# Row maxima of the attention scores over two score banks in one instruction

### What is the reference?

```python
# x, ctx: 16 sequences of 128 tokens, width 256; 32 query heads of 8, 8 key groups of 4 heads
q = layernorm(x) @ Wq.T;  k = ctx @ Wk.T;  v = ctx @ Wv.T
attn = softmax(q k / sqrt(8))          # per head, 128 x 128 scores
x = x + (attn @ v) @ Wfc.T + bfc
# feed-forward: 4 of 16 experts per token (router softmax, top 4) and a shared part
xt = layernorm(x)
g = silu(xt @ we1) * (xt @ we3) * cw   # per expert, cw = 0 where not chosen
x = x + silu(xt @ ws1) * (xt @ ws3) @ ws2 / 5 + 4/5 * sum(g @ we2)
```

### What was edited?

The two banks psS0 and psS1 become one tile psS of two banks. TensorE writes both with two products behind one wait and signals once; VectorE reads both in one reduction of 1024 columns to 8 maxima per partition and signals once. The next pair of products waits until that reduction has read both banks. The places of the products and reductions in the two engines' orders change with it: one pair in the place of two or three groups, and in TensorE's order the transposed products 1 and 2 (`scores_T`) stand ahead of pairs 2 and 3.

```diff
-        psST0, psST1, psO, psM, psS0, psS1 = banks([
+        psST0, psST1, psO, psM, psS = banks([
             ("psST0", [P, 2 * GH * S]), ("psST1", [P, 2 * GH * S]), ("psO", [P, HEADS // 2, VW]), ("psM", [P, 2 * D]),
-            ("psS0", [P, GH * S]), ("psS1", [P, GH * S])])
-        psS, psST = [psS0, psS1], [psST0, psST1]
+            ("psS", [P, 2, GH * S])])
+        psST = [psST0, psST1]
...
-            def maximum(b, g, slot):
-                dve.wait_ge(s_psum, GROUPS * b + g + 1)
-                if g == 0:
+            def maxima(b, pair, slot):
+
+                half, j = pair // HALVES, 2 * (pair % HALVES)
+                dve.wait_ge(s_psum, PAIRS * b + pair + 1)
+                if pair == 0:
                     wait(dve, maxT_psum, b - STACKS + 2)
-                dve.tensor_reduce(mx[slot][:, :, g // GH, g % GH], psS[g % 2][:].rearrange("p (q t) -> p q t", q=QUADS),
-                                  AX, ALU.max).then_inc(max_made, 1)
+                dve.tensor_reduce(mx[slot][:, :, half, j:j + 2].rearrange("p q j -> p j q"),
+                                  psS[:].rearrange("p j (q t) -> p j q t", q=QUADS), AX, ALU.max).then_inc(max_made, 1)
...
             def dve_batch(b, slot, turn):
                 one_on, two_on = ((slot + i) % STACKS for i in (1, 2))
                 if exists(b + 1):
-                    maximum(b + 1, 3, one_on)
+                    maxima(b + 1, 1, one_on)
                 if exists(b - 1):
                     combine(b - 1, 0)
                 if exists(b + 1):
-                    for g in (4, 5, 6, 7):
-                        maximum(b + 1, g, one_on)
+                    maxima(b + 1, 2, one_on)
+                    maxima(b + 1, 3, one_on)
                 if exists(b + 2):
                     wait(dve, st_psum, PAIRS * (b - 1))
                     block_keys(b + 2, two_on)
@@ -759,15 +756,11 @@
                 if exists(b - 1):
                     combine(b - 1, 1)
                 if exists(b + 2):
-                    for g in (0, 1):
-                        maximum(b + 2, g, two_on)
-                if exists(b + 2):
-                    maximum(b + 2, 2, two_on)
+                    maxima(b + 2, 0, two_on)
...
-            def scores(b, g, slot, turn):
-
-                if g == 0:
+            def scores(b, pair, slot, turn):
+
+                if pair == 0:
                     pe.wait_ge(stack_in[slot], 16 * (turn + 1))
                     pe.wait_ge(ks_made, b + 1)
                     pe.wait_ge(ks_other_made, b + 1)
                     if known(b) and b == 0:
                         pe.wait_ge(ks_ready, STACKS)
-                wait(pe, max_made, GROUPS * b + g - 1)
-                mm(psS[g % 2][:], qs[slot][0:ROWS, g * S:(g + 1) * S], ks[slot][0:ROWS, :, g // GH, :],
-                   start=True, stop=True).then_inc(s_psum, 1)
+                wait(pe, max_made, PAIRS * b + pair)
+                for i in range(2):
+                    g = 2 * pair + i
+                    ins = mm(psS[:, i, :], qs[slot][0:ROWS, g * S:(g + 1) * S], ks[slot][0:ROWS, :, g // GH, :],
+                             start=True, stop=True)
+                ins.then_inc(s_psum, 1)
 
             def maxima_T(b, slot):
-                pe.wait_ge(max_made, GROUPS * (b + 1))
+                pe.wait_ge(max_made, PAIRS * (b + 1))
...
                 one_on, two_on = slot_after(slot, turn, 1), slot_after(slot, turn, 2)
                 scores_T(b, 0, slot, turn)
                 if exists(b + 1):
-                    scores(b + 1, 3, *one_on)
+                    scores(b + 1, 1, *one_on)
                 if exists(b - 1):
                     values(b - 1, 1)
                 if exists(b - 2):
                     project(b - 2)
+                scores_T(b, 1, slot, turn)
                 if exists(b + 1):
-                    scores(b + 1, 4, *one_on)
-                    scores(b + 1, 5, *one_on)
-                scores_T(b, 1, slot, turn)
+                    scores(b + 1, 2, *one_on)
                 if exists(b - 1):
                     values(b - 1, 2)
+                scores_T(b, 2, slot, turn)
                 if exists(b + 1):
-                    scores(b + 1, 6, *one_on)
-                    scores(b + 1, 7, *one_on)
-                scores_T(b, 2, slot, turn)
+                    scores(b + 1, 3, *one_on)
                 if exists(b - 1):
                     values(b - 1, 3)
                 if exists(b + 1):
@@ -1084,15 +1077,11 @@
                 scores_T(b, 3, slot, turn)
                 if exists(b + 2):
                     scores(b + 2, 0, *two_on)
-                    scores(b + 2, 1, *two_on)
                 values(b, 0)
                 if exists(b - 1):
                     transpose_O(b - 1)
-                if exists(b + 2):
-                    scores(b + 2, 2, *two_on)
-
-            for g in range(3):
-                scores(1, g, 1, 0)
+
+            scores(1, 0, 1, 0)
```

More of the change, by code:

```diff
@@ L630, in max_row @@
                 dve.tensor_copy(mrow[slot][:], psM[0:HEADS, 0:P]).then_inc(row_made, 1)
-            def first_maxima(i):
-                for g in (2 * i, 2 * i + 1):
-                    maximum(0, g, 0)
             dve.memset(V3[:, :, :, 3 * HD:3 * HD + 1], 1.0)
@@ L681, in maxima_in @@
                 if c == NC - 1:
-                    first_maxima(i)
+                    maxima(0, i, 0)
             stats_x(0)
@@ L761, in dve_batch @@
                 if exists(b + 2):
-                    for g in (0, 1):
-                        maximum(b + 2, g, two_on)
-                if exists(b + 2):
-                    maximum(b + 2, 2, two_on)
+                    maxima(b + 2, 0, two_on)
                 if exists(b - 2):
                     x1_stats(b - 2)
-            for g in range(3):
-                maximum(1, g, 1)
+            maxima(1, 0, 1)
             dve.wait_ge(bias_added, NC)
@@ L962, in scores_in @@
                 if c == NC - 1:
-                    for g in (2 * i, 2 * i + 1):
-                        scores(0, g, 0, 0)
+                    scores(0, i, 0, 0)
             def queries(c, half):
```

### What does the profiler show before the change?

One profiled execution on the slowest core, in us unless ns is written; L12 is line 12 of the kernel. 1 busy time (PEld: TensorE's weight loads), 2 busy tenths in 40 slices (PEclk: granted clock), 3 DMA queues, 4 the chain that ended last, 5 costly groups with the idle time before them and its releaser, 6 DMA issues.

```text
span 670.3 us, 9551 instructions
## 1 busy us (share of the span) xinstructions
PE 569.8 (85%) x3104; PEld 424.9 (63%) x3104; DVE 414.0 (62%) x762; ACT 294.9 (44%) x434; POOL 205.1 (31%) x128
## 2 busy tenths in 40 slices
PE   5977344788778878878898899999999999999996
PEld 3443133555455545556677678888888888888884
DVE  4777333877888888778849664444544555444553
ACT  2543144666756766593653333332223223333231
POOL 8544034755676676670445310000000000000000
PEclk9978655777777777796998899999999999999999
DMA  8447221110011000000253452122211222112210
GB/s 295 117 146 179 102 102 51 48 28 25 24 43 30 24 25 24 2 2 1 71 168 102 114 94 59 37 67 68 65 48 46 63 63 63 47 47 63 63 47 31
DMA packets 34073, 45.17 MB, mean 67 GB/s; under 512 B 2624, under 2 KB 20416, under 8 KB 34048
## 3 DMA queue, kind: packets, MB, share of 16 engines
q1 hardware_dynamic: 31632, 36.46, 19.1%
q0 software_dynamic: 1600, 7.87, 3.9%
q10 hardware_dynamic: 816, 0.52, 0.3%
HBM read 36.06 MB, written 8.52 MB: 67 GB/s over the span
## 4 chain that ended last, share of the span: by engine, by line
PE 61%; DVE 13%; DMA 10%; issue 7%; SPq 5%; ACT 1%; POOL 1%; DVEq 0%; ACTq 0%; POOLq 0%
PE psY L1165 15%; PE psH L1145 14%; PE psG L1145 14%; DMA q_scratch<-qhl 7%; PE psS L944 5%; PE psM L1058 4%; SPq L288 4%; PE psST L1025 4%; DVE mx L624 2%; DVE glo L791 2%; POOL plo L586 1%; DVE O L728 1%; DMA shares<-share_scratch 1%; DMA xres<-in_x 1%; PE psO L1043 1%
## 5 line engine op out<-in xcount | busy, mean ns | idle before, releaser
L586 POOL TENSOR_TENSOR plo<-p,phi 128x1024 f16<-128x1024 f32 x63 | 134.7, 2158 | 99.5 <-ACT p L439 96.0
L624 DVE TENSOR_REDUCE mx<-psS 128x4 f32<-128x512 f32 x128 | 83.8, 686 | 55.6 <-PE psS L944 55.5
L460 ACT ACTIVATE ghi<-h 128x512 fp32r<-128x512 f32 x80 | 50.4, 630 | 138.5 <-DVE h L786 112.5
L1165 PE MATMUL psY<-ghi,W 128*128 128x512 f32 x320 | 101.6, 399 | 5.5 <-DVE glo L791 5.4
L1145 PE MATMUL psH<-x2hi,W 128*128 (+1 forms) x320 | 100.2, 395 | 0.0
L1145 PE MATMUL psG<-x2hi,W 128*128 (+1 forms) x320 | 98.5, 389 | 0.0
L437 ACT ACTIVATE phi<-psST 128x1024 f16<-128x1024 f32 x64 | 66.2, 1034 | 63.6 <-PE psST L1025 63.2
L783 DVE TENSOR_TENSOR h<-h,psG 128x512 f32<-128x512 f32 x64 | 44.0, 687 | 80.4 <-PE psG L1145 73.7
L791 DVE TENSOR_TENSOR glo<-h,ghi 128x512 fp32r<-128x512 f32 x80 | 61.8, 773 | 47.3 <-ACT ghi L460 47.1
L944 PE MATMUL psS<-ks,qs 96*128 96x512 f32 x128 | 68.4, 599 | 25.6 <-DVE ks L663 20.0
L455 ACT ACTIVATE h<-psH 128x512 f32<-128x512 f32 x80 | 47.8, 597 | 79.2 <-PE psH L1145 56.3
(11 more groups left out here) (141 smaller groups left out, 748.5 us busy)
## 6 DMA issues: line engine op xcount, KB each, us to landing
shares<-share_scratch SPq DMA_DIRECT2D x64, 256.0 KB, 3.2
raw<-in_W POOLq DMA_DIRECT2D x20, 384.0 KB, 3.6
q_scratch<-qhl SPq DMA_DIRECT2D x24, 256.0 KB
qs<-q_scratch SPq DMA_DIRECT2D x16, 384.0 KB, 4.0
cT<-in_ctxT SPq DMA_DIRECT2D x4, 512.0 KB, 11.5
xres<-in_x SPq DMA_DIRECT2D x4, 512.0 KB, 10.9
out<-xres SPq DMA_DIRECT2D x4, 512.0 KB, 3.0
wq<-in_WqT ACTq DMA_DIRECT2D x1, 256.0 KB, 10.5
```

The lines of the kernel that those rows point to most:

```text
L460: act.activation(ghi[u % GR][:], h[u % 2][:], ACT.Copy).then_inc(ghi_made, 1)
L586: pool.tensor_tensor(plo[r][:], p32[r][:], phi[r][:], ALU.subtract).then_inc(plo_made, 1)
L624: dve.tensor_reduce(mx[slot][:, :, g // GH, g % GH], psS[g % 2][:].rearrange("p (q t) -> p q t", q=QUADS), AX, ALU.max).then_inc(max_made, 1)
L1165: ins = mm(psY[m][:], Wu[u][:, wp, at:at + P], gs[u % GR][:], start=u == 0 and i == 0, stop=u == UNITS - 1 and i == 2)
```

### How long did it take before?

| | before |
|---|---|
| device time, median of 3 | 669.96 us (668.77 to 672.22) |
| span of the profiled execution | 670.3 us |
| TensorE busy | 569.8 us (85%) |
| VectorE busy | 414.0 us (62%) |
| ScalarE busy | 294.9 us (44%) |
| GpSimd busy | 205.1 us (31%) |
| reductions mx<-psS | 128 of 686 ns, 83.8 us in all; idle before them 55.6 us, nearly all for psS |
| products psS<-ks,qs | 128, mean 599 ns |
| plo on GpSimd | 63 of 2158 ns |

### What was predicted before the run?

The prediction took the order of hand-overs between TensorE and VectorE to set attention's lap, neither engine being full. A loss of 1.4 to 2 us over about fourteen laps, less overlap, made +20 us: 690 us, range 675 to 702.

### What happened to the run time?

Slower: a run takes 3.3% more time than it did.

The changed kernel takes 691.20 us (median of 4 runs, 690.47 to 692.10), the kernel before 671.09 us (668.77 to 673.21): a ratio of 1.033, 95% interval 1.028 to 1.038. It is slower by about 20 us.

What follows compares the result with a forecast made beforehand.

Steps and rivals of the forecast that it cites:

- One reduction saves one fixed cost: In attention, a reduction of 1024 columns saves an estimated 0.1 us; four a batch save at most 0.4 us.
- Pair 3's product must wait for pair 2's reduction: The lap's last part becomes product, read 1.2, product 0.71, read 1.2 us, with hand-overs of about 0.1.
- The last reduction ends 1.4 us later in each lap: Pair 2's reduction starts near 231.5 instead of 230.25 us; pair 3's ends near 234.7 instead of 233.31.
- The key blocks, coming later, are held by GpSimd: VectorE's key blocks likely wait for GpSimd's next instruction to end, so 1.4 to 2 us a batch is expected.
- The time, 690 us: Whole kernel: about fourteen laps add 20 to 28 us, less overlap +20; chance 0.83 of slower by over 0.5%.
- The way to the other side: Earlier GpSimd start lets both key blocks slip between its instructions: 0.3 us less a batch, 666 us; faster chance 0.07.

### Why was the prediction right, and where its steps missed?

The main cause of the 20 us is in the hand-overs between TensorE's score products and VectorE's reductions. Two parts of the change make it: the two banks no longer take turns, and two pairs of products stand behind the transposed products. With one product, one signal and one reduction per bank again, and nothing else undone, the kernel took 681.9 us against 691.2. With only the two pairs of products put ahead again it took 679.9 us. With both it took 668.8 us, 1.0014 of the kernel before (0.997 to 1.006). What is left of the change, the place of the first two pairs, shows no cost within that interval. How much of the loss passes through the hand-overs themselves and how much through VectorE's waits for GpSimd that follow from them is read from the trace below, and no run parts the two cleanly.

A lap here is one batch of attention, from one transpose of O (the attention output) to the next; a batch has four pairs of score banks, 0 to 3, and its O is made in two halves on VectorE. VectorE also makes two of the key blocks that a later batch needs, and GpSimd makes `plo`, the low part of the exponentials.

Point by point:

- **One reduction saves one fixed cost.** The forecast was 1.2 us for 1024 columns; it takes 1222 ns, where two of 512 columns back to back took 1.29 us. Right. The saving of 0.07 us a pair is lost beside what one pair waits.
- **Pair 3's product must wait for pair 2's reduction.** Right, and small where it was looked for. In twelve laps in the middle 0.82 us of idle time stand before pair 3's reduction every time, but before the change it had been up to 0.88 us already, 0.6 on average. From the start of pair 2's reduction to the end of pair 3's it takes 3.2 us, where it had taken 2.8 to 3.3 (3.04 on average): 0.14 us more, about what the forecast's own times give (3.2 against 3.06). What turns are worth shows when they are put back: in most laps the four single reductions then take 2.6 us without a gap, and the lap is 14.13 us in place of 14.69.
- **The last reduction ends 1.4 us later in each lap.** The mechanism was right, its size was not. From the transpose of O to the end of pair 3's reduction the chain of waits gives 8.27, 8.70 and 8.77 us before, 8.58 on average, and 9.63, 9.13 and 9.46 us after, 9.41 on average: 0.8 us later. The miss is in when pair 2's reduction starts. It was put 6.9 us after the transpose of O and came 5.95 to 6.44 us after it (5.49 to 5.64 before). The forecast kept the old time of the first part of the lap; with pair 1's two products side by side, those and the transposed product took 0.85 + 0.87 = 1.72 us in one lap, where they had taken 0.71 + 1.01 + 0.43 = 2.15 us.
- **The key blocks, coming later, are held by GpSimd.** Wrong as said: they took 2.5 us before and 2.3 to 2.8 us in the laps after. It was O that paid. From the end of pair 3's reduction to the transpose of O a lap takes 4.6 us before and 5.3 to 5.8 us after, 0.8 more, because the O of half 1 takes 1.3 to 2.0 us in place of 1.0. The O of half 0, which the forecast left out, takes 1.77 us in place of 0.29, and in two of the three laps it, and not the product, is what holds pair 2's reduction (no idle time between the two). So part of the 0.8 us above is a wait for GpSimd too. It is no cause by itself: with the products and reductions put back it still took 2.13 us, and the loss was gone. The sum of both parts, 0.8 + 0.8, fell on the lower part of the 1.4 to 2 us a lap that had been forecast; twelve laps in the middle grew by 1.44 us each, 17 of the 20 us.
- **The time, 690 us.** It came out at 691.2, by a term too large for the hand-overs (1.4 us for 0.8) and one too small for GpSimd (0 to 0.6 us, and on the key blocks, for 0.8 on O). That the total fits so closely is in part luck; a right total doesn't make its terms right.
- **The way to the other side**, that an earlier transposed product would start GpSimd earlier and let both key blocks slip between two of its instructions (666 us), did not come. In two laps of the kernel with only the two pairs of products put ahead again the key blocks did take 0.6 us, and those laps were 11.8 and 12.0 us long; in the other laps of the same kernel they took 0.9 to 3.8 us.

Is GpSimd the cause, then? No. With GpSimd's instruction cut to an eighth of its columns (0.43 us in place of 2.14) in both kernels, the kernel before took 607.8 us and the changed one 657.1 us. The loss grew from 20 to 49 us. So those meetings are no root of the loss; with them, part of what the two banks and the order are worth doesn't show. In the kernel before they hold VectorE for some 1.9 us in the key blocks and 0.7 us in O in each lap; that TensorE makes products meanwhile, and that the loss is smaller with them for this reason, is argued and was not tried by itself. With GpSimd's instruction cut, banks in turns alone brought 657.1 down to 621.1 us.

How a meeting looks is plain in the trace. The O of half 0 takes 0.29 us when GpSimd is idle; in the kernel after it began at 211.83 us, 0.5 us after an instruction of GpSimd of 2.14 us had begun, and ended at 213.60, 0.15 us after that one's end. The Trainium skill, page "SBUF — State Buffer", section "Who interferes with whom", has this as an exclusive lock on a pair of ports that the two engines share: a VectorE instruction with two inputs in SBUF contends with a GpSimd instruction that reads SBUF. O has two inputs in SBUF, plo reads SBUF, and the trace agrees, with 1.77 us in place of 0.29.

The clock is part of the size, and these runs don't part it from the waits. From 120 to 280 us, inside attention, the granted clock was 0.76 before and 0.70 after, with TensorE busy 127.0 and 115.0 us of 160. With GpSimd's instruction cut it was 1.00 in the kernel before and 0.73 in the changed one between 110 and 190 us. The clock sets the price of TensorE's work: the four products of the projection took 1.98 us in one lap of the kernel after, and 1.11 us in the kernel before with GpSimd's instruction cut, where the clock was 1.00 (2.4 GHz). The Trainium skill, page "TensorE: Matmul & The Clock Gate", Part 1, says that the throttled state is the default and that activity releases it. The two kernels with GpSimd's instruction cut agree: from 150 to 190 us TensorE was busy 37.35 us of 40 at a clock of 1.00 in the kernel before, and 34.05 us at 0.71 in the changed one. But its busy time alone doesn't tell the clock: with the banks in turns there, it was busy 34.08 us of 40 at 0.88.

### What carries over to other kernels?

Joining two instructions over two buffers saves one fixed cost (0.07 us here) and makes a double buffer a single one: of two joined reads in a row the second then waits for a whole product and its hand-over, 0.82 us here in every lap, where the wait had been anything from none to 0.88. Don't judge such a change by the sum of the waits for the buffer alone: that sum was 55.6 us before and 54.2 after, and the kernel lost 20 us. Put each part of the change back by itself. When a chain goes over two engines in turn, the order of the other work on the producing engine counts as much as the buffers, and both should be tried alone.

### What was unexpected?

- The kernel before with GpSimd's plo cut to 128 columns fell by 62 us, to 607.8 us, with laps of 8.5 us in place of 13.25 and a granted clock of 1.00. From the waits for GpSimd in one lap (1.9 us of key blocks, 0.7 of O) some 2.6 us a lap, or 39 us over fifteen laps, had been in sight. What the next limit would be was not looked at: ScalarE, busy 39.80 us of 40 there.
- A fixed order doesn't make laps alike: in the kernel with only the two pairs of products put ahead again, the pair of key blocks took 0.6 us in one lap and 3.8 in another, and the laps 11.8 and 15.8 us.
- With only the banks in turns again, 0.4 us less idle time before pair 3's reduction was met by 0.7 us more in the key blocks (3.29 against 2.59 us) in the laps compared. A gain in one wait can be handed on to another: here to VectorE's wait for GpSimd.
